# Macaron block around a recurrence on one core: pre-branch statistics one tile ahead, work moved between the places of a step, guide products padded to 128, spare products on TensorE

## Chip, core and metric

One core of a Trainium2 chip. The metric is the device time of the core in microseconds (us). Engines: TensorE (PE in the profile; PEld are its weight loads), VectorE (DVE), ScalarE (ACT), GpSimd (POOL) and SyncE (SP, which issues the transfers).

## What is computed

The input is x of 4 sequences x 1024 time steps x 128 features. In order, with LN a layer norm over the features:

- x = x + 0.5 * FFN(LN(x)), with FFN(u) = T(gelu(T(u, up)), down), T dividing by the root mean square and multiplying by weights that are rounded to -1, 0 and 1 (512 hidden features). Below this is the **pre branch**.
- x = x + the recurrence over LN(x): h(t) = tanh(Wi x(t) + b + Wh h(t-1)), 1024 steps one after the other for 4 sequences at once.
- x = x + 0.5 * FFN(LN(x)), the same FFN: the **post branch**.
- x = x + 0.5 * N(LN(x)). N is an attention layer whose output is added along an axis in such a way that only its layer norm with gain and offset is left to compute here.
- x = x + trajectory(LN(x)): differences between neighbouring times, their length, their direction against 64 guide vectors (softmax), and a weighted mean over 8 times.
- x = x + 0.5 * N(LN(x)) once more.

## The kernel before

**Tiles and places.** A tile is 32 time steps x 4 sequences = 128 rows, so there are 32 tiles (`TILES`) of 32 steps (`STEPS`). The recurrence runs without a pause through all 1024 steps; everything else is put into it by hand. A loop over the round r (from -1 to 31) and the place k (0 to 31) is written out for each engine, and each engine's `turn(r, par, k)` issues its part of step k and the `fill(r, par, k)` of that place. In round r the pre branch works for tile r+1 (counted from 0; in the code the semaphores count n_pre = r+2), the post branch for tile r-1 (n_a), the trajectory for tile r-2 (n_b), the last norm and the store for tile r-3 (n_c). After the last step the remaining stages run by the list of `after_recurrence`.

**A step.** ScalarE writes `HF` (line 383) and `h_near` (line 384), both the tanh of Z, in fp32 and in fp16. TensorE multiplies `h_near` by `wh_low` into ZP (line 881), ScalarE makes `guess` of ZP (line 390), VectorE makes `h_lo` = HF - guess (line 470). Z of the next step is summed from three products of `guess` with the bf16 parts of Wh (line 883) and one of `h_lo` with `wh_low` (line 891). Each of these products has 4 columns. TensorE's order in a turn k is: the ZP product of step k, the three Z products, the `h_lo` product, then `fill` of place k-1. ScalarE's is: `fill(k)`, then guess, HF and h_near of step k+1. VectorE's is: `fill(k)`, then `h_lo` of step k+1. GpSimd runs its fills in order, with no part in the step.

**What waits.** Each engine runs its list in order; a semaphore wait holds up all that stands behind it. `after(engine, name, n)` waits for the n-th result of that name.

**Names used below.** `up` (line 893): eight products of 128 columns, two per 128 hidden features, of the hi and lo halves of the normalised tile, into the banks U0 (the first four) and U1. `down` (line 906): eight products of 128 columns. `gram` (line 913): four products of 256 columns that give the sum of squares. `transpose` (line 921) goes through TensorE with an fp32 identity. `gelu_high` and `gelu_full` (lines 396, 402): ScalarE's gelu of half a bank pair in fp16 and fp32. `g_low` (line 300): GpSimd's rest of the two. `root` (line 309): powers +0.5 and -0.5 on GpSimd (sd, r, rms, mag). `ffn_den`, `ffn_scale`, `normalise`: the steps from sd to `xs`, the operand of the first transpose. `low` (line 497): the lo half from PSUM. Three guide products (line 1003) have 64 stationary columns, three more (line 1028) 64 stationary rows; `th`, `omt`, `rec`, `ex` lie between them.

Of the kernel before, what the change touches and what calls it, by code (L numbers as in the profile page):

```python
# [17 lines left out]
fp16 = mybir.dt.float16  # L18
# [4 lines left out]
P = 128  # L23
# [17 lines left out]
TAIL_DELAY = 6  # L41


def build(nc, x, wup_t, wdown_t, wi_t, wh_t, b_i, b_h, guides, ln_g, ln_b, ident32, ident16, diag_mask,
          window_mats, window_eps, out):
    ctx = ExitStack()
    with ctx:
# [27 lines left out]
        guide_hat = sb("guide_hat", [P, 2, GUIDES], fp16)  # L75
        guide_val = sb("guide_val", [GUIDES, 2, D + 1], fp16)
# [59 lines left out]
        mw, mwg, c1, c2, rsum = (sb(n, [P, 1]) for n in ("mw", "mwg", "c1", "c2", "rsum"))  # L136
# [3 lines left out]
        ex_hi, ex_lo = sb("ex_hi", [GUIDES, P], fp16), sb("ex_lo", [GUIDES, P], fp16)  # L140
# [13 lines left out]
        T, A = TA[:, 0:P], TA[:, 2 * P:2 * P + D + 1]  # L154
# [7 lines left out]
        for n in ("lnbn", "lnmv", "lnve", "lnr", "xn", "xnT", "xnhi", "xnlo", "hT", "x2",  # L162
                  "n1bn", "n1mv", "n1ve", "n1r", "n1u", "n1ug", "n1xb", "x4", "ebn", "emv", "eve", "er", "emb",
                  "shift", "diff", "mag2", "mag", "magc", "irec", "imag", "mw", "mwg", "c1", "unit", "unitT",
# [4 lines left out]
                  "in_x0", "in_x", "in_up", "in_down", "in_id", "in_mask", "in_r", "in_b1", "in_b", "in_g", "in_i16", "in_c", "in_ln",  # L169
                  "split", "abs", "thr_sum", "thr", "tern", "below", "gprep", "gps", "gpe", "ones",  # L170
                  "pconst", "bsplit", "biased", "ones16", "lnready", "passed", "passed_sp"):
# [43 lines left out]
        def _(sp):  # L215
            def moves(r, par, k, only=None):
                _, _, traj, last = stages(r, only)

                n_b, n_c, shifted = r - 1, r - 2, r - 2
                row, col = (r - 3) * P, (r - 3) * D  # L220
                if k == 7 and traj:
                    p = par
                    after(sp, "emb", n_b)
                    sp.sem_inc(S["passed_sp"], 1)
                    after(sp, "diff", shifted)
                    sp.dma_start(emb_before[BATCH:P, :], emb[p][0:P - BATCH, :]).then_inc(S["shift"], 16)
                    if r == 2:
                        sp.dma_start(emb_before[0:BATCH, :], emb[p][0:BATCH, :]).then_inc(S["shift"], 16)
# [18 lines left out]
            for c in range(4):  # L247
                lo, hi = max(c * TILES // 4, 1), (c + 1) * TILES // 4
                sp.dma_start(X[:, lo * D:hi * D].rearrange("p (n d) -> p n d", d=D),
                             x[lo * P:hi * P, :].rearrange("(n p) d -> p n d", p=P)).then_inc(S["in_x"], 16)  # L250
# [21 lines left out]
        def _(pool):  # L272
            nc.gpsimd.memset(p_half[:], 0.5).then_inc(S["pconst"], 1)
            nc.gpsimd.memset(p_mhalf[:], -0.5).then_inc(S["pconst"], 1)
            nc.gpsimd.memset(ones16[:], 1.0).then_inc(S["ones16"], 1)
            pool.wait_ge(S["pconst"], 2)
# [36 lines left out]
            def fill(r, par, k, only=None):  # L313
                pre, first, traj, last = stages(r, only)
                n_pre, n_a, n_b, n_c = r + 2, r, r - 1, r - 2
                if k == 0 and traj:
                    after(pool, "n1u", n_b)
                    nc.gpsimd.tensor_tensor(N1["ug"][:], N1["u"][:], half_g[:], ALU.mult).then_inc(S["n1ug"], 1)
                if k == 1 and pre:
# [3 lines left out]
                if k == 6 and traj:  # L323
                    root(e_r[:], e_mv[:, 2:3], p_mhalf[:], "eve", "er", n_b)
                if k == 8 and last:
                    root(N2["r"][:], N2["mv"][:, 2:3], p_mhalf[:], "n2ve", "n2r", n_c)
                    nc.gpsimd.tensor_tensor(N2["xb"][:], x5[:], half_b[:], ALU.add).then_inc(S["n2xb"], 1)
# [13 lines left out]
                if k == 17:  # L341
                    if pre:
                        root(F["pre"]["rms"][:], F["pre"]["ss"][:], p_half[:, 0:1], "press", "prerms", n_pre)
                    if traj:
                        after(pool, "c1", n_b)
                        nc.gpsimd.tensor_tensor(vn[:], unit[:], c1[:].to_broadcast([P, D]),
                                                ALU.mult).then_inc(S["vn"], 1)
# [788 lines left out]
```

## Time and profile before

| | |
|---|---|
| median of 3 runs | 705.73 us (705.15 to 705.96) |
| the profiled execution | 705.07 us |
| its span, first to last instruction | 703.3 us |
| TensorE busy | 544.0 us (77%), 7139 products |
| VectorE busy | 539.2 us (77%) |
| ScalarE busy | 492.5 us (70%) |
| GpSimd busy | 325.7 us (46%) |

How to read it: busy time is the sum of the durations in the profile. Products overlap in TensorE's pipeline, so a busy TensorE is not one that multiplies all the time. The page gives the shares of engines, and the chain that ended last; the timeline of an engine gives the start and the duration of each instruction, from which the length of a step is read as the distance between two rows of `HF`.

### The profile page before, as it was taken

To read this page: it belongs to the slowest core of one execution; us is meant where nothing else is said; L and a number is where in the kernel's file an instruction comes from. 1 tells how busy PE (TensorE), PEld (TensorE's weight loads), DVE (VectorE), ACT (ScalarE), POOL (GpSimd) and SP (SyncE) were. 2 spreads that over 40 slices of the span, in tenths; PEclk is the share of its full clock that TensorE was granted. 3 is DMA by queue.
4 is the path that set the end of the run, shared out by engine and by line. 5 is a ranking of instruction groups with operands and counts; after the bars stand their busy time and mean duration, and the time that the engine had idled before them with its cause. 6 is when DMAs were issued, how large, how long until landed. Compare 5 with 4: busy or idle time off the path is not lost.

```text
span 703.3 us, 22269 instructions
## 1 busy us (share of the span) xinstructions
PE 544.0 (77%) x7139; PEld 415.1 (59%) x7139; DVE 539.2 (77%) x3208; ACT 492.5 (70%) x3650; POOL 325.7 (46%) x595
## 2 busy tenths in 40 slices
PE   3677888888878888888888888888888888888631
PEld 2455566666665666666666666666666666666410
DVE  5456887777878877787888777788877778887664
ACT  1577777777777777777777777777777777777611
POOL 2244445455544454554444445544454555444332
DMA  7000000000000000000000000000000000000000
GB/s 189 10 2 5 7 5 10 9 10 9 10 5 8 8 10 9 10 9 10 6 6 10 9 10 9 10 9 7 6 10 9 10 9 10 5 11 6 9 9 11
DMA packets 15594, 9.10 MB, mean 13 GB/s; under 512 B 1330, under 2 KB 15348, under 8 KB 15476
## 3 DMA queue, kind: packets, MB, share of 16 engines
q1 hardware_dynamic: 15476, 7.67, 4.1%
q8 instruction: 56, 0.92, 0.5%
q14 instruction: 62, 0.51, 0.2%
HBM read 3.48 MB, written 2.10 MB: 8 GB/s over the span
## 4 chain that ended last, share of the span: by engine, by line
PE 51%; ACT 25%; DVE 14%; issue 5%; DMA 2%; POOL 1%; SPq 1%; POOLq 0%; DVEq 0%
PE U L852 12%; PE ZP L856 10%; PE DN L852 8%; PE Z L852 8%; ACT guess L390 7%; PE TA L923 6%; ACT HF L383 6%; ACT h_near L384 4%; PE TA L852 4%; PE Z L856 4%; DVE h_lo L470 2%; DMA emb_before<-emb 2%; DVE v L709 2%; ACT pre_g_parts L399 2%; ACT v_hi L394 1%
## 5 line engine op out<-in xcount | busy, mean ns | idle before, releaser
L852 PEld LDWEIGHTS Z<-guess,wh_parts 128*128 128x128 bf16 x3069 | 164.8, 106 | 204.2 <-issue 173.8
L390 ACT ACTIVATE guess<-ZP 128x4 f16<-128x4 f32 x1024 | 176.6, 173 | 145.0 <-PE ZP L856 136.8
L856 PE MATMUL ZP<-h_near,wh_low 128*128 128x4 f16 x1023 | 171.7, 168 | 111.6 <-ACT h_near L384 104.4
L470 DVE TENSOR_TENSOR h_lo<-HF,guess 128x4 f16<-128x4 f32 x1024 | 160.9, 157 | 93.8 <-ACT HF L383 86.7
L852 PE MATMUL Z<-guess,wh_parts 128*128 128x4 f16 x3069 | 226.6, 167 | 0.0
L384 ACT ACTIVATE h_near<-Z 128x4 f16<-128x4 f32 x1024 | 173.4, 169 | 0.0
L856 PE MATMUL Z<-h_lo,wh_low 128*128 128x4 f16 x1023 | 168.1, 164 | 1.0 <-DVE h_lo L470 0.3
L383 ACT ACTIVATE HF<-Z 128x4 f32<-128x4 f32 x1024 | 162.0, 158 | 3.0 <-PE Z L856 0.4
L879 PEld LDWEIGHTS <-wh_low 128*128 128x128 f16 x1023 | 137.5, 134 | 19.5 <-issue 11.2
L889 PEld LDWEIGHTS <-wh_low 128*128 128x128 f16 x1023 | 106.5, 104 | 0.0
L311 POOL TENSOR_TENSOR n_r<-n_mv,p_mhalf 128x1 f32<-128x1 f32 x64 | 35.0, 547 | 125.6 <-DVE n_mv L490 125.6
L305 POOL TENSOR_TENSOR pre_g_parts<-pre_g,pre_g_parts 128x256 f16<-128x256 f32 x64 | 43.4, 678 | 25.8 <-ACT pre_g L404 22.2
L305 POOL TENSOR_TENSOR post_g_parts<-post_g,post_g_parts 128x256 f16<-128x256 f32 x64 | 42.9, 670 | 2.6 <-ACT post_g L404 2.5
L311 POOL TENSOR_TENSOR post_rms<-post_ss,p_half 128x1 f32<-128x1 f32 x32 | 17.4, 542 | 49.6 <-DVE post_junk L517 49.6
L852 PE MATMUL U<-down_w,post_g_parts 128*128 128x128 f16 x256 | 37.7, 303 | 1.5 <-POOL post_g_parts L305 1.5
L852 PE MATMUL DN<-down_w,pre_g_parts 128*128 128x128 f16 x256 | 37.6, 302 | 1.6 <-POOL pre_g_parts L305 1.6
L852 PE MATMUL DN<-pre_g_parts 128*128 128x256 f16 x128 | 37.5, 399 | 0.0
L852 PE MATMUL U<-post_g_parts 128*128 128x256 f16 x128 | 37.5, 398 | 0.0
L852 PE MATMUL U<-pre_a_lo,up_w 128*128 128x128 f16 x128 | 36.7, 314 | 0.0
L311 POOL TENSOR_TENSOR e_r<-e_mv,p_mhalf 128x1 f32<-128x1 f32 x32 | 18.5, 578 | 37.7 <-DVE e_mv L484 37.7
L311 POOL TENSOR_TENSOR ln_r<-ln_mv,p_mhalf 128x1 f32<-128x1 f32 x32 | 17.4, 543 | 39.6 <-DVE ln_mv L484 39.6
L852 PE MATMUL U<-pre_a_hi,up_w 128*128 128x128 f16 x128 | 33.8, 291 | 1.5 <-DVE up_w L748 1.5
(194 smaller groups left out, 1389.2 us busy)
## 6 DMA issues: line engine op xcount, KB each, us to landing
result<-X SPq DMA_DIRECT2D x32, 64.0 KB, 1.6
emb_before<-emb SPq DMA_DIRECT2D x32, 62.0 KB
X<-x SPq DMA_DIRECT2D x3, 512.0 KB, 7.1
emb_before<-emb SPq DMA_DIRECT2D x32, 2.0 KB
X<-x SPq DMA_DIRECT2D x1, 448.0 KB, 4.2
w<-w_up_t SPq DMA_DIRECT2D x1, 256.0 KB, 2.9
w<-w_down_t SPq DMA_DIRECT2D x1, 256.0 KB, 3.3
wmats<-window_mats SPq DMA_DIRECT2D x1, 192.0 KB, 5.3
```

The source lines that it names most:

```text
L305: nc.gpsimd.tensor_tensor(f["g_parts"][:, b, 1, :], f["g"][:, half * 256:half * 256 + 256].rearrange("p (b c) -> p b c", b=2), f["g_parts" ...
L311: nc.gpsimd.tensor_tensor(dst, src, exponent, ALU.pow).then_inc(S[made], 1)
L383: nc.scalar.activation(HF[:, cols], Z[par][:, cols], ACT.Tanh).then_inc(h_ready, 1)
L384: nc.scalar.activation(h_near[par][:, cols], Z[par][:, cols], ACT.Tanh).then_inc(near_ready, 1)
L390: nc.scalar.activation(guess[par][:, cols], ZP[:, cols], ACT.Tanh).then_inc(guess_ready, 1)
L399: nc.scalar.activation(F[s]["g_parts"][:, 2 * half:2 * half + 2, 0, :], U[half][:, 0:256].rearrange("p (b c) -> p b c", b=2), ACT.Gelu)
L470: nc.vector.tensor_tensor(h_lo[par][:, cols], HF[:, cols], guess[par][:, cols], ALU.subtract).then_inc(hlo_ready, 1)
L852: return nc.tensor.matmul(dst, stationary, moving, start=start, stop=stop, skip_group_check=True)
L856: return nc.tensor.add_instruction(mybir.InstMatmult(name=nc.get_next_instruction_name(), start_tensor_calc=start, stop_tensor_calc=stop, ...
L879: nc.tensor.ldweights(wh_low[:])
L889: nc.tensor.ldweights(wh_low[:])
L923: nc.tensor.transpose(T, src, id32[:]).then_inc(S[made], 1)
```

## The change

- The pre branch's statistics and its normalised tile `xs` are made one round earlier (for tile r+2 in places 8 to 15), so that its transpose stands in place 3. That transpose goes into the bank DN (`T_pre`) and no longer into TA.
- Work is moved: on TensorE the pre branch's `up` to places 6 and 8, `down` to 11 and 13, `gram` to 14 and 15; post `up` to 10 and 12; biases to 4. ScalarE, VectorE and GpSimd follow. GpSimd's new order is in the diff; `presd` stands in place 12, ahead of `mag`.
- The double wait in front of post `up` goes (its wait for `preg0` moves to the `h_lo` product of place 11). `passed` semaphore increments ahead of VectorE's aggregates go, and `mwg` is folded into `c1`.
- SP: the large copy of the neighbouring rows waits for `emb` alone; the 2 KB copy is issued in place 13 of the round before.
- `guide_hat`, `guide_val` and what lies between have 128 rows and columns, with zeros in the added half.
- `keep_busy`: one product of 384 columns with the loaded `wh_low` into an unused part of a bank, in TensorE's places 2, 5, 9, 16, 20 and 25, which hold no other product now. `spare`: products of 128 columns, 40 before the first operand is waited for, and 14, 14, 28 and 8 in turns 7, 13, 24 and 26 of round -1. Their results are not used.

```diff
+FREE_PLACES = (2, 5, 9, 16, 20, 25)
+HEAD_SPARE = {7: 14, 13: 14, 24: 28, 26: 8}
-        guide_hat = sb("guide_hat", [P, 2, GUIDES], fp16)
-        guide_val = sb("guide_val", [GUIDES, 2, D + 1], fp16)
+        guide_hat = sb("guide_hat", [P, 2, P], fp16)
+        guide_val = sb("guide_val", [P, 2, D + 1], fp16)
-        th, omt, rec, ex = (sb(n, [GUIDES, P]) for n in ("th", "omt", "rec", "ex"))
+        th, omt, rec, ex = (sb(n, [P, P]) for n in ("th", "omt", "rec", "ex"))
-        T, A = TA[:, 0:P], TA[:, 2 * P:2 * P + D + 1]
+        T, A, T_pre = TA[:, 0:P], TA[:, 2 * P:2 * P + D + 1], DN[:, 0:P]
...
 # SP
                 if k == 7 and traj:
-                    after(sp, "diff", shifted)
...
-                    else:
-                        sp.dma_start(emb_before[0:BATCH, :], emb[1 - p][P - BATCH:P, :]).then_inc(S["shift"], 16)
-                if k == 15 and last:
+                if k == 13 and traj and r - 1 < TILES:
+                    after(sp, "diff", n_b)
+                    sp.dma_start(emb_before[0:BATCH, :], emb[par][P - BATCH:P, :]).then_inc(S["shift"], 16)
+                if k == 14 and last:
...
 # GpSimd
+                if k == (23 if r < 0 else 12) and r + 2 < TILES:
+                    root(F["pre"]["sd"][:], F["pre"]["mv"][:, 1:3], p_half[:], "preve", "presd", r + 3)
-                if k == 1 and pre:
+                if k == 1 and r < 0:
                     root(F["pre"]["sd"][:], F["pre"]["mv"][:, 1:3], p_half[:], "preve", "presd", n_pre)
-                if k == 6 and traj:
+                if k == 5 and traj:
                     root(e_r[:], e_mv[:, 2:3], p_mhalf[:], "eve", "er", n_b)
-                if k == 10 and pre:
+                if k == 9 and pre:
                     g_low("pre", n_pre, 0)
-                if k == 11 and last:
+                if k == 10 and last:
                     after(pool, "n2u", n_c)
...
-                if k == 12 and pre:
+                if k == 11 and pre:
                     g_low("pre", n_pre, 1)
-                if k == 14 and traj:
+                if k == 13 and traj:
                     root(mag[:], mag2[:], p_half[:, 0:1], "mag2", "mag", n_b)
-                if k == 15 and first:
+                if k == 14 and first:
                     g_low("post", n_a, 0)
...
 # ScalarE
-                if k == 6 and pre:
-                    high(F["pre"]["a_hi"][:], T, "prexsT", "prea_hi", n_pre)
+                if k == 4 and pre:
+                    high(F["pre"]["a_hi"][:], T_pre, "prexsT", "prea_hi", n_pre)
+                if k == 7 and pre:
+                    gelu_high("pre", n_pre, 0)
...
                 if k == 9 and pre:
-                    gelu_high("pre", n_pre, 0)
+                    gelu_full("pre", n_pre, 0)
...
-                if k == 16 and traj:
+                if k == 15 and traj:
                     after(act, "mag", n_b)
...
 # VectorE
-                dve.sem_inc(S["passed"], 1)
...
+                if k == 8:
+                    if prepared and r >= 0:
+                        stats(fp["bn"][:], tile_of(r + 2), "prebn")
...
+                if k == 14 and prepared and r >= 0:
+                    ffn_den("pre", r + 3)
+                    ffn_scale("pre", r + 3)
+                if k == 15:
+                    if traj:
+                        after(dve, "mag", n_b)
+                        nc.vector.tensor_scalar(magc[:], mag[:], MAG_EPS, None, ALU.max).then_inc(S["magc"], 1)
+                    if prepared and r >= 0:
+                        normalise(fp["xs"][:], tile_of(r + 2), fp["mv"], fp["scale"][:], "prescale", "prexs", r + 3)
...
-                    nc.vector.tensor_tensor(mwg[:], mw[:], igscale[:], ALU.mult).then_inc(S["mwg"], 1)
+                    nc.vector.tensor_scalar(c1[:], mw[:], igscale[:], (1.0 - GUIDE) * LO, ALU.mult,
+                                            ALU.mult).then_inc(S["c1"], 1)
...
-                    if only is None and 0 <= r < TILES - 2:
-                        stats(fp["bn"][:], tile_of(r + 2), "prebn")
...
 # TensorE
+                if k == 11 and r >= 1:
+                    after(pe, "preg0", min(r + 2, TILES))
                 nc.tensor.ldweights(wh_low[:])
                 pe.wait_ge(hlo_ready, r * STEPS + k)
...
-                if k == 5 and pre:
+                if k == 3 and pre:
...
+                    transpose(F["pre"]["xs"][:], "x2" if first else "prexs", r if first else r + 2, "prexsT", T_pre)
+                if k == 6 and pre:
+                    for i in range(4):
+                        up("pre", r + 2, i)
                 if k == 7 and first:
-                    if pre:
-                        after(pe, "prea_lo", r + 2)
                     transpose(F["post"]["xs"][:], "postxs", r, "postxsT")
...
-                    mm(A[0:GUIDES, 0:P], guide_hat[:, 0, :], u_hi[:], True, False)
+                    mm(A[:, 0:P], guide_hat[:, 0, :], u_hi[:], True, False)
...
+            def keep_busy(par):
+                loaded(Z[1 - par][:, P:4 * P], wh_low[:], up_w[:, 0:3 * P], False, False)
+
+            def spare(count, opens=False):
+                for i in range(count):
+                    mm(Z[1][:, P:2 * P], ones16[:], ones16[:], opens and i == 0, False)
+
             def turn(r, par, k):
                 opening = r == 0 and k == 0
+                if r == -1:
+                    spare(HEAD_SPARE.get(k, 0))
...
                     low_step(r, par, k)
+                    if k - 1 in FREE_PLACES:
+                        keep_busy(par)
                 if k:
                     fill(r, par, k - 1)
 
+            pe.wait_ge(S["ones16"], 1)
+            spare(40, True)
             pe.wait_ge(S["in_id"], 16)
```

The rest of VectorE's moves: n1's epsilon goes from place 30 to 31, `x2`'s statistics from 2 to 1, the statistics of `x4` from 5 to 3 and 4, the pre branch's `low` from 6 to 5, `emb` from 7 to 6, the post branch's `low` from 8 to 9, `diff` from 13 to 12, the output sum from 14 to 13; `v`'s weight column is made in place 18, ahead of `u_lo`.

## Rows read from the trace of the kernel before

**Rows 1.** The page: the span, and the chain that ended last by engine.
```profile
span 703.3 us, 22269 instructions
...
PE 51%; ACT 25%; DVE 14%; issue 5%; DMA 2%; POOL 1%; SPq 1%; POOLq 0%; DVEq 0%
```

**Rows 2.** Timeline of ACT, first and last HF of 1024: start us, us, engine, line, operation.
```profile
19.60 0.17 ACT L383 ACTIVATE HF<-Z 128x4 f32<-128x4 f32 x1
...
664.82 0.16 ACT L383 ACTIVATE HF<-Z 128x4 f32<-128x4 f32 x1
```

**Rows 3.** Timeline, one step of tile 14 (place 5), fill work left out.
```profile
305.08 0.16 ACT L383 ACTIVATE HF<-Z 128x4 f32<-128x4 f32 x1
...
305.27 0.16 DVE L470 TENSOR_TENSOR h_lo<-HF,guess 128x4 f16<-128x4 f32 x1
...
305.37 0.16 PE L856 MATMUL ZP<-h_near,wh_low 128*128 128x4 f16 x1 [0.33 <-ACT h_near L384]
...
305.48 0.16 PE L856 MATMUL Z<-h_lo,wh_low 128*128 128x4 f16 x1
...
305.68 0.16 ACT L383 ACTIVATE HF<-Z 128x4 f32<-128x4 f32 x1
```

**Rows 4.** Timeline of ACT, HF at places 0, 1, 16, 18 to 21, 26, 27, 32 of tile 14.
```profile
301.94 0.16 ACT L383 ACTIVATE HF<-Z 128x4 f32<-128x4 f32 x1
302.62 0.16 ACT L383 ACTIVATE HF<-Z 128x4 f32<-128x4 f32 x1
...
311.98 0.16 ACT L383 ACTIVATE HF<-Z 128x4 f32<-128x4 f32 x1
...
313.36 0.16 ACT L383 ACTIVATE HF<-Z 128x4 f32<-128x4 f32 x1
313.97 0.16 ACT L383 ACTIVATE HF<-Z 128x4 f32<-128x4 f32 x1
314.60 0.16 ACT L383 ACTIVATE HF<-Z 128x4 f32<-128x4 f32 x1
315.28 0.16 ACT L383 ACTIVATE HF<-Z 128x4 f32<-128x4 f32 x1
...
318.31 0.16 ACT L383 ACTIVATE HF<-Z 128x4 f32<-128x4 f32 x1
318.94 0.16 ACT L383 ACTIVATE HF<-Z 128x4 f32<-128x4 f32 x1
...
322.05 0.16 ACT L383 ACTIVATE HF<-Z 128x4 f32<-128x4 f32 x1
```

**Rows 5.** Timeline of DVE around HF 311.98 (place 16), with what ended its idle time.
```profile
312.02 0.15 DVE L629 TENSOR_SCALAR magc<-mag 128x1 f32<-128x1 f32 x1 [0.29 <-POOL mag L311]
```

**Rows 6.** Timeline of PE, the ZP product behind three guide products (place 20).
```profile
314.95 0.18 PE L856 MATMUL ZP<-h_near,wh_low 128*128 128x4 f16 x1
```

**Rows 7.** Timeline of PE, three of four products of an `up` half (place 11).
```profile
309.42 0.27 PE L852 MATMUL U<-post_a_hi,up_w 128*128 128x128 f16 x1
309.48 0.31 PE L852 MATMUL U<-post_a_lo,up_w 128*128 128x128 f16 x1
...
309.69 0.31 PE L852 MATMUL U<-post_a_lo,up_w 128*128 128x128 f16 x1
```

**Rows 8.** Stretches: us, PE, PEld, DVE, ACT, POOL busy, granted clock, DMA share, GB/s.
```profile
300.00:322.00 22.00, 18.14 (x243) 13.84 (x243) 18.19 (x112) 16.51 (x125) 10.18 (x19) 1.00 0.03 8
```

**Rows 9.** Timeline of ACT, a gelu, the guess and HF behind it (place 9).
```profile
307.94 0.39 ACT L399 ACTIVATE pre_g_parts<-U 128x256 f16<-128x256 f32 x1
308.22 0.17 ACT L390 ACTIVATE guess<-ZP 128x4 f16<-128x4 f32 x1
308.31 0.16 ACT L383 ACTIVATE HF<-Z 128x4 f32<-128x4 f32 x1
```

**Rows 10.** Groups by line, GpSimd: busy us, mean ns, idle before.
```profile
L305 POOL TENSOR_TENSOR pre_g_parts<-pre_g,pre_g_parts 128x256 f16<-128x256 f32 x64 | 43.4, 678 | 25.8 <-ACT pre_g L404 22.2
```

**Rows 11.** Timeline of PE in the head: the first `up` product.
```profile
8.30 0.29 PE L852 MATMUL U<-pre_a_hi,up_w 128*128 128x128 f16 x1 [1.51 <-DVE up_w L748]
```

More of the change, by code:

```diff
@@ L163, in build @@
                   "n1bn", "n1mv", "n1ve", "n1r", "n1u", "n1ug", "n1xb", "x4", "ebn", "emv", "eve", "er", "emb",
-                  "shift", "diff", "mag2", "mag", "magc", "irec", "imag", "mw", "mwg", "c1", "unit", "unitT",
+                  "shift", "diff", "mag2", "mag", "magc", "irec", "imag", "mw", "c1", "unit", "unitT",
                   "uhi", "ulo", "dots", "th", "omt", "rec0", "rec1", "ex", "exhi", "exlo", "infl", "rsum", "c2",
@@ L556, in fill @@
+                if k == 1 and first:
+                    after(dve, "hT", n_a)
+                    nc.vector.tensor_tensor(x2[pa][:], DN[:, 0:P], x1[pa][:], ALU.add).then_inc(S["x2"], 1)
+                    after(dve, "x2", n_a)
+                    stats(fa["bn"][:], x2[pa][:], "postbn")
                 if k == 2:
                     if first:
-                        after(dve, "x2", n_a)
-                        stats(fa["bn"][:], x2[pa][:], "postbn")
+                        aggr(fa["mv"][:, 0:2], fa["bn"][:], "postbn", "postmv", n_a)
@@ L623, in fill @@
                     nc.vector.tensor_tensor(diff[:], emb[pb][:], emb_before[:], ALU.subtract).then_inc(S["diff"], 1)
-                if k == 14 and last:
+                if k == 13 and last:
                     after(dve, "n2ug", n_c)
                     nc.vector.tensor_tensor(tile_of(r - 3), N2["ug"][:], N2["xb"][:], ALU.add).then_inc(S["x6"], 1)
-                if k == 15 and traj:
-                    after(dve, "mag", n_b)
-                    nc.vector.tensor_scalar(magc[:], mag[:], MAG_EPS, None, ALU.max).then_inc(S["magc"], 1)
-                    after(dve, "magc", n_b)
-                    nc.vector.reciprocal(irec[:], magc[:]).then_inc(S["irec"], 1)
+                if k == 14 and prepared and r >= 0:
+                    ffn_den("pre", r + 3)
+                    ffn_scale("pre", r + 3)
@@ new lines, in fill @@
+                if k == 15:
+                    if traj:
+                        after(dve, "mag", n_b)
+                        nc.vector.tensor_scalar(magc[:], mag[:], MAG_EPS, None, ALU.max).then_inc(S["magc"], 1)
+                    if prepared and r >= 0:
+                        normalise(fp["xs"][:], tile_of(r + 2), fp["mv"], fp["scale"][:], "prescale", "prexs", r + 3)
+                    if traj:
+                        after(dve, "magc", n_b)
+                        nc.vector.reciprocal(irec[:], magc[:]).then_inc(S["irec"], 1)
@@ L664, in fill @@
                     c = slice(half * P // 2, (half + 1) * P // 2)
-                    after(dve, "omt", n_b)
+                    after(dve, "vn" if half else "omt", n_b)
                     nc.vector.reciprocal(rec[:, c], omt[:, c]).then_inc(S[f"rec{half}"], 1)
@@ L974, in fill @@
                         up("pre", r + 2, i)
-                if k == 8 and pre:
-                    for i in (2, 3, 4, 5):
-                        up("pre", r + 2, i)
-                if k == 9 and pre:
-                    for i in (6, 7):
-                        up("pre", r + 2, i)
-                if k == 11 and first:
+                if k == 10 and first:
+                    if r == TILES:
+                        after(pe, "preg0", r)
                     for i in range(4):
                         up("post", r, i)
-                if k == 12 and pre:
+                if k == 11 and pre:
```

207 lines of the change are left out of this document (104 added, 103 removed).

## The prediction

> **What bounds the kernel now.** I read the page first: span and chain [rows 1]. TensorE, ScalarE and VectorE share the chain, 51, 25 and 14%, so no engine is simply full: they hand a result round. The timeline shows the ring. The 1024 tanh into HF begin at 19.60 and end with the one at 664.82 [rows 2]: a head of 19.6 us, 645.2 us for 1023 steps, a tail of 38.5. In one step [rows 3] the `h_lo` product starts 0.20 before the next HF, ZP starts 0.29 behind HF, and the `h_lo` product at 0.40. That one also waits for VectorE: `h_lo` starts 0.19 behind HF, lasts 0.16, and 0.05 later the product starts. So two paths end at nearly the same time, through h_near, ZP and three products, and through VectorE. VectorE has some 0.02 to spare; whatever in its `fill` ends later lengthens the step.
>
> Next, the distance between HF rows [rows 4]. From place 21 to 26 five steps take 3.03, so a **plain step** is 0.606, and 1023 of them 619.9. The other 25.3 us are long steps. The tile takes 20.11, against 32 x 0.606 = 19.39: 0.72 too much, 23.0 in 32 tiles; 2.3 are left for the first tiles and for irregular steps. Of the 0.72 place 0 has 0.07, places 16 and 17 together 0.17, place 20 0.07, places 19 and 26 0.024 each; the remaining 0.36 is spread over the others, places 7, 8 and 29 above all.
>
> Last, the clock. The column of the granted clock reads 1.00 [rows 8], but products of 128 columns start 0.105 apart (two in 0.21 [rows 7]): 1.2 columns per ns, the lower of TensorE's two levels (1.2 and 2.4 GHz). I go by the spacing. Even the dense places 8 to 16 of every tile, where this row stands, have not lifted it. The Trainium skill (TensorE: Matmul & The Clock Gate, Part 1: The HAM clock gate) calls the lower level the default and says that activity releases it; the spacing agrees with the first half, no row here shows the second.
>
> **The change part by part.**
>
> *VectorE's long places.* At place 16 VectorE stands until `mag` comes, 0.04 behind HF [rows 5], with all its list and `h_lo` behind it. Now `diff`, the square and `mag` are a place earlier, and `magc` keeps its place: the wait goes. In place 17 `mwg` and one operand fewer stand behind `imag`. In place 0 `v_lo` came late because v was finished behind two other operations and the statistics stood ahead; v is now first and the statistics are gone. The fills of places 2, 5 and 6 each lose one operation. I count the pre branch's seven moved operations at nothing: the fills of places 8, 9, 10, 14 and 15 hold one or two others each, and a step has room for 0.606 less the 0.16 of `h_lo` [rows 3]; without that cover seven times 0.16 or more, over 1.1 us a tile. What stays late: `u_lo` in fill 18 and the two operations of fill 25, that is the 0.024 at place 19 and at place 26.
>
> *TensorE's long places.* Behind three guide products ZP starts 0.35 after its HF (314.60 to 314.95 [rows 4, 6]) and not 0.29. These are the only products with a stationary operand narrower than 128; three ordinary ones fit in the 0.49 between the `h_lo` product and ZP. At width 128 the 0.07 of place 20 goes, and as much at place 29. Place 8 had a transpose behind a double wait and then two products; now each has a place of its own. The 384 columns of `keep_busy` last 0.32 at 1.2 columns per ns and lie in the same 0.49, in places with nothing else: nothing; uncovered they would cost 6 x 0.32 x 32 = 61 us.
>
> *The first gelu, place 7.* It waits for four products that are issued in the same turn as the HF before it; ScalarE then holds guess and HF behind the gelu. By rows 7 the fourth product ends 0.27 + 0.31 = 0.58 after the first starts, 0.61 after the `h_lo` product, 0.41 after HF. The gelu starts 0.04 later, guess 0.28 behind it, HF 0.09 behind that [rows 9]: 0.82 instead of 0.606. So **+0.2 per tile at the lower level**. With columns at half the time (0.053 for 128) the four end 0.21 sooner: 0 to 0.03.
>
> *The clock.* 40 products of 128 columns, some 4.3 us without a gap, run before TensorE's first operand arrives, then more fill the head's waits, and `keep_busy` the emptier places. If that lifts the level and holds it, columns cost half; the long places that TensorE causes go. In a plain step just one latency follows the clock, `h_lo` product to HF; ZP and its three products gain nothing, since `h_lo` arrives when they do. The 4-column product lasts 0.16 [rows 3], of which columns are 0.003. How much of the rest follows the clock no row shows: nothing, or half of it all (0.08 a step, 82 us). Half of it all is unlikely, as reading operands and signalling are in it (0.05 from VectorE's end to the product's start [rows 3] is signalling alone). The fixed part varied by 0.02 between the head's first product of 128 columns and the loop's (0.29 and 0.27 [rows 7, 11]); nearest to that I take **0.015 a step**, ends 0 and 0.035 for the range. The same page (Single matmul latency) has (219 + N)/1.2 and (398 + N)/2.4 ns at the two levels; the estimate for N = 4 is 18 ns, 3 us below my sum, while rows 3 have 0.16 where its lower level gives 0.186.
>
> *Queues.* SP: the large copy loses a wait and the small one in front of `diff`; the small one now waits for `diff` in place 13, with only the store of place 14 behind it, which has 25 places until the next copy. GpSimd: `presd` comes between the second low half and `mag`; vn goes ahead of `prerms`, which VectorE reads two places later. From the end of the gelu in place 9 (0.39 long [rows 9]; I take 0.52 behind HF) GpSimd has two low halves, `n2ug`, `presd` and `mag`; at 0.68 each [rows 10] 3.4 us, and until `magc` there are 6 x 0.606 + 0.27 - 0.52 = 3.4. It just fits.
>
> *Head.* The first `up` product, at 8.30, had waited for its weights [rows 11]; 14 spare products now stand between that wait and it, and 14 more between the halves of `down`. At 0.107 up to 3.0, some 0.3 of them under GpSimd's second half: **+2.7** at the lower level. At the upper one half of that, less 0.9 or so for head products with half the columns: **+0.5**. The 28 and the 8 lie under the norm's chain on VectorE and GpSimd; without it up to 3.9.
>
> *Tail.* Latencies of VectorE and GpSimd; fewer small operations, at most 1 us off: I take 0.
>
> **Sum, upper level.** 1023 x (0.606 - 0.015) = 604.6; long steps 0.10 a tile (place 7 0.03, place 26 0.024 + 0.015, as VectorE's time there does not shrink, smaller ones 0.03) 3.2; irregular 2.3: 610.1, so 35.1 less than 645.2. With the head +0.5: 705.07 - 34.6 = 670.5 for the profiled execution. The median was 0.66 above it: **671**.
>
> **Rivals.**
> *A, the spare products change nothing* (the change doesn't do what it says): the lower level stays. 619.9 + 32 x (0.20 + 0.05) + 2.3 = 630.2, 15.0 less; head +2.7: 692.8, with the 0.66 **693**. For it: the dense places never lifted the level. Against: nothing in the trace is as dense as 40 products without a gap.
> *B, the level goes up and down*: half of the time at each, halfway between A and the forecast: **682**. For it: from place 29 to 31 TensorE has, but for one product of 128 columns, only its 4-column ones. The skill's page (A second HAM failure mode: psum-queue depth-cycling) tells of a kernel whose short idle times between groups of products made the clock swing between both levels; by it the result is this one.
> *C, slower: GpSimd becomes the bound at place 15.* If `mag` comes later than its readers can bear (ScalarE's mw has about 0.15 to spare), every further 0.1 lengthens every tile by 0.1. At the lower level it decides from 0.4 per tile (12.5 / 31): 0.7 late gives 0.55 x 31 = 17 over A, **710**. For it: the sum above has no slack. Against: a low half is among the longest of the five.
>
> **How the numbers follow.** Forecast 0.66, A 0.20, B 0.09, C 0.05. The range reaches from the forecast with 0.035 a step, 671 - 20 = 651, and a tail 1 us and a head a little shorter, 648, to A with a head or a GpSimd wait 4 to 5 us dearer, 698. The forecast with 0 a step is 686 and lies inside. A measurement tells 0.2% (1.4 us) from no change: faster 0.95 (forecast, A, B); C mostly slower, 0.04; 0.01 between.
>
> **What would show it.** Products of 128 columns 0.055 apart in the loop: upper level; 0.105: A. Plain steps of 0.59 or 0.606. HF rows: places 0, 16, 17, 20, 29 plain; place 7 at 0.8 in A. HF of the first step near 20.1 or 22.3. `magc` no longer idle for `mag`. Wrong would be: plain steps below 0.57 (most of a product's latency follows the clock), or VectorE's `h_lo` late in places 8 to 15.

## The result, and the profile after

The changed kernel takes 694.27 us (median of 4 runs, 693.83 to 694.94); the kernel before took 705.44 (4 runs, 705.14 to 705.96) on the same chip. The ratio is 0.9842, 95% interval [0.9825, 0.9859]: 11.2 us faster. The forecast was 671, 23 us too low, though the measured time lies in its range (648 to 698); rival A, "the spare products change nothing", gave 693. The profiled execution took 694.94, its span is 693.2.

The page of the changed kernel, answering to [rows 1]: the granted clock in 40 slices, and the chain by engine.

```profile
PEclk7555555555555555555555555555555555555555
...
PE 77%; ACT 15%; issue 3%; DVE 3%; POOL 1%; DMA 0%; POOLq 0%; SPq 0%
```

TensorE has risen from 51 to 77% of the chain, and that is no loss: `keep_busy` fills its pauses, so the chain walked back along TensorE meets little idle time there (with the head's spare products out it is 76%, with `keep_busy` out too 61%). The row to read is PEclk: half speed from the second slice to the last.

The ring, answering to [rows 2] (timeline of ACT, first and last HF):

```profile
21.82 0.17 ACT L391 ACTIVATE HF<-Z 128x4 f32<-128x4 f32 x1
...
656.50 0.16 ACT L391 ACTIVATE HF<-Z 128x4 f32<-128x4 f32 x1
```

So the head has grown from 19.60 to 21.82 (+2.2), the 1023 steps have shrunk from 645.2 to 634.7 (-10.5), and the tail (693.2 - 656.5) from 38.5 to 36.7 (-1.8): together -10.1, the difference of the two spans.

The clock by stretch, answering to [rows 8] (stretch, length; busy time and instructions of PE, PEld, DVE, ACT and POOL; granted clock, share of the transfers, GB/s):

```profile
4.00:7.00 3.00, 1.63 (x20) 1.34 (x17) 2.56 (x9) 0.28 (x1) 0.10 (x1) 1.00 0.81 221
...
12.00:20.00 8.00, 8.00 (x65) 7.18 (x63) 2.67 (x13) 0.28 (x1) 2.03 (x4) 0.50 0.65 155
21.00:24.00 3.00, 1.35 (x18) 0.83 (x17) 1.41 (x8) 1.45 (x12) 0.00 (x0) 1.00 0.00 0
...
300.00:322.00 22.00, 20.05 (x257) 14.11 (x249) 17.98 (x109) 16.45 (x125) 11.25 (x20) 0.50 0.03 8
```

The first stretch begins under the last of the 40 products: the upper level (2.4 GHz) is granted there, and from 7.4 to 12 it is the lower one (1.2 GHz, granted clock 0.50). Then the spare products keep TensorE busy for all of the 8 us from 12 to 20; behind them the upper level is granted again, while the first steps already run. From 26 to 36 it is the lower level (0.50, TensorE busy for 7.82 of 10 us), and in the middle of the kernel too, although TensorE is busy for 20.05 of 22 us. It was lifted twice, and not held.

The plain step at the upper level (ACT, HF inside the second raised stretch) is the most telling row:

```profile
23.75 0.16 ACT L391 ACTIVATE HF<-Z 128x4 f32<-128x4 f32 x1
24.36 0.16 ACT L391 ACTIVATE HF<-Z 128x4 f32<-128x4 f32 x1
```

0.61 from one to the next, as at the lower level below. (Here the column alone gives the level; a raised stretch whose products bear it out stands with the experiments.) The tile of [rows 4] after the change (ACT, HF at places 0, 1, 2; 7, 8, 9; 13, 14; 16, 18; 20):

```profile
300.32 0.16 ACT L391 ACTIVATE HF<-Z 128x4 f32<-128x4 f32 x1
300.93 0.16 ACT L391 ACTIVATE HF<-Z 128x4 f32<-128x4 f32 x1
301.60 0.16 ACT L391 ACTIVATE HF<-Z 128x4 f32<-128x4 f32 x1
...
304.64 0.16 ACT L391 ACTIVATE HF<-Z 128x4 f32<-128x4 f32 x1
305.42 0.18 ACT L391 ACTIVATE HF<-Z 128x4 f32<-128x4 f32 x1
306.05 0.16 ACT L391 ACTIVATE HF<-Z 128x4 f32<-128x4 f32 x1
...
308.48 0.16 ACT L391 ACTIVATE HF<-Z 128x4 f32<-128x4 f32 x1
309.17 0.17 ACT L391 ACTIVATE HF<-Z 128x4 f32<-128x4 f32 x1
...
310.39 0.16 ACT L391 ACTIVATE HF<-Z 128x4 f32<-128x4 f32 x1
311.61 0.16 ACT L391 ACTIVATE HF<-Z 128x4 f32<-128x4 f32 x1
...
312.85 0.16 ACT L391 ACTIVATE HF<-Z 128x4 f32<-128x4 f32 x1
```

Places 0, 16, 17 and 20, which had 0.06 to 0.10 too much, take 0.61 (16 and 17 together 1.22; place 20 by the medians). Long are now place 1 (0.67), place 7 (0.78), its follower 8 (0.63), and place 13 (0.69). Medians over tiles 3 to 29, taken from all HF rows to the nanosecond, against 0.607: place 1 +0.059, 7 +0.178, 8 +0.024, 13 +0.077, 14 +0.009, 19 and 26 +0.025 each; the other 25 are plain.

Why these three are long. **Place 7**, answering to [rows 7] and [rows 9]: the first and the fourth `up` product (PE), and ScalarE's gelu and guess behind them.

```profile
304.46 0.27 PE L877 MATMUL U<-pre_a_hi,up_w 128*128 128x128 f16 x1
...
304.74 0.31 PE L877 MATMUL U<-pre_a_lo,up_w 128*128 128x128 f16 x1
```

```profile
305.08 0.38 ACT L407 ACTIVATE pre_g_parts<-U 128x256 f16<-128x256 f32 x1 [0.21 <-PE U L877]
305.37 0.17 ACT L398 ACTIVATE guess<-ZP 128x4 f16<-128x4 f32 x1
```

The fourth ends at 305.05, the gelu starts at 305.08, guess stands behind it: the order of events and nearly the size that the prediction gave.

**Place 13** (timelines of DVE, POOL, ACT): `diff` beside GpSimd's second low half, and the square that waits for it.

```profile
308.14 0.63 DVE L644 TENSOR_TENSOR diff<-emb,emb_before 128x128 f32<-128x128 f32 x1
```

```profile
307.95 0.67 POOL L307 TENSOR_TENSOR pre_g_parts<-pre_g,pre_g_parts 128x256 f16<-128x256 f32 x1
```

```profile
308.81 0.31 ACT L434 ACTIVATE sq_junk<-diff 128x128 f32<-128x128 f32 x1
```

The low half ends at 308.62, `diff` at 308.77, the square starts at 308.81; unhindered it would have started behind h_near (308.55), by estimate 0.05 later, at 308.60.

**Place 1** (POOL, then DVE): n1's root starts only after its epsilon, which the change put in place 31, and n_u waits for it with `h_lo` behind.

```profile
300.21 0.68 POOL L313 TENSOR_TENSOR n_r<-n_mv,p_mhalf 128x1 f32<-128x1 f32 x1 [1.17 <-DVE n_mv L497]
```

```profile
300.93 0.35 DVE L502 TENSOR_SCALAR n_u<-x,n_mv,n_r 128x128 f32<-128x128 f32 x1 [0.25 <-POOL n_r L313]
```

What the prediction wanted gone is gone: `magc` no longer waits for `mag` [rows 5], and behind the three products of place 19, now 128 wide, ZP starts 0.29 behind its HF (312.85), not 0.35 [rows 6].

```profile
310.06 0.14 DVE L654 TENSOR_SCALAR magc<-mag 128x1 f32<-128x1 f32 x1
```

```profile
313.14 0.16 PE L881 MATMUL ZP<-h_near,wh_low 128*128 128x4 f16 x1
```

In the head, answering to [rows 11], 14 spare products stand between the wait for the weights and the first `up` (9.52, before 8.30), 14 between the halves of `down` (from 12.17), and 28 ahead of the transpose (from 16.23). These 28 are not quite free: the transpose starts at 19.19, 0.34 after its operand xn is done; without the head's spare products it is 0.05.

```profile
8.05 1.68 PE L877 MATMUL Z<-ones 128*128 128x128 bf16 x14 [1.49 <-DVE up_w L772]
9.52 0.31 PE L877 MATMUL U<-pre_a_hi,up_w 128*128 128x128 f16 x1
```

### The profile page after: what moved, and what is told of

Same layout as the page of the kernel before. It is cut to its first block, busy times and chain, and to the rows that moved or that the text cites. A ratio compares the mean times of both kernels' runs of the same rounds, so it can differ in the third digit from the quotient of the medians.

```text
span 693.2 us, 22291 instructions
## 1 busy us (share of the span) xinstructions
PE 602.1 (87%) x7435; PEld 418.0 (60%) x7243; DVE 534.0 (77%) x3176; ACT 486.7 (70%) x3650; POOL 329.2 (47%) x597
## 4 chain that ended last, share of the span: by engine, by line
PE 77%; ACT 15%; issue 3%; DVE 3%; POOL 1%; DMA 0%; POOLq 0%; SPq 0%
PE U L877 16%; PE ZP L881 15%; PE Z L881 13%; PE Z L877 12%; PE DN L877 8%; ACT guess L398 5%; PE TA L877 5%; ACT HF L391 3%; PE TA L950 3%; ACT h_near L392 3%; ACT pre_g_parts L407 2%; PE DN L950 1%; PE ZP L877 1%; ACT pre_a_hi L402 1%; DMA w<-w_up_t 0%
## 5 line engine op out<-in xcount | busy, mean ns | idle before, releaser
L877 PEld LDWEIGHTS Z<-guess,wh_parts 128*128 128x128 bf16 x3069 | 161.3, 105 | 219.9 <-issue 179.7
L478 DVE TENSOR_TENSOR h_lo<-HF,guess 128x4 f16<-128x4 f32 x1024 | 164.9, 161 | 107.1 <-ACT HF L391 86.8
L881 PE MATMUL ZP<-h_near,wh_low 128*128 128x4 f16 x1023 | 167.9, 164 | 53.2 <-ACT h_near L392 49.0
L392 ACT ACTIVATE h_near<-Z 128x4 f16<-128x4 f32 x1024 | 176.1, 172 | 0.0
L904 PEld LDWEIGHTS <-wh_low 128*128 128x128 f16 x1023 | 141.2, 138 | 8.0
L916 PEld LDWEIGHTS <-wh_low 128*128 128x128 f16 x1023 | 106.5, 104 | 0.0
L881 PE MATMUL Z<-up_w,wh_low 128*128 128x384 f16 x192 | 91.7, 478 | 0.0
L313 POOL TENSOR_TENSOR n_r<-n_mv,p_mhalf 128x1 f32<-128x1 f32 x64 | 39.1, 611 | 84.5 <-DVE n_mv L497 84.5
L502 DVE TENSOR_SCALAR n_u<-x,n_mv,n_r 128x128 f32<-128x128 f32 x64 | 27.3, 427 | 10.2 <-POOL n_r L313 10.1
L694 DVE RECIPROCAL rec<-omt 128x64 f32<-128x64 f32 x64 | 34.6, 543 | 0.0
```

What stands on the lines that cost most here:

```text
L313: nc.gpsimd.tensor_tensor(dst, src, exponent, ALU.pow).then_inc(S[made], 1)
L392: nc.scalar.activation(h_near[par][:, cols], Z[par][:, cols], ACT.Tanh).then_inc(near_ready, 1)
L478: nc.vector.tensor_tensor(h_lo[par][:, cols], HF[:, cols], guess[par][:, cols], ALU.subtract).then_inc(hlo_ready, 1)
L694: nc.vector.reciprocal(rec[:, c], omt[:, c]).then_inc(S[f"rec{half}"], 1)
L877: return nc.tensor.matmul(dst, stationary, moving, start=start, stop=stop, skip_group_check=True)
L881: return nc.tensor.add_instruction(mybir.InstMatmult(name=nc.get_next_instruction_name(), start_tensor_calc=start, stop_tensor_calc=stop, ...
```

## The experiments

Each ran beside the kernel before on the same chip, whose median was 704.92 to 705.35; an interval is that of the ratio.

### The spare products out, in the head and everywhere

```diff
-HEAD_SPARE = {7: 14, 13: 14, 24: 28, 26: 8}
+HEAD_SPARE = {}
-            spare(40, True)
```
and, in the second kernel, `FREE_PLACES = ()` as well.

> The changed kernel without the spare products of the head (the 40 and the 14, 14, 28 and 8); keep_busy stays. Theory (the spare products buy nothing, their place in the head is paid for): first HF at 19.5 to 19.9 instead of 21.82, 1023 steps in 634.7 as in the changed kernel, so about 2.1 less: 692.1 us. Rival (the dense head gives back in faster head products and first steps what it takes): 694 or more, with a later first HF or longer first steps.

> The changed kernel without any spare product, in the head or in the loop. Theory (keep_busy lies beside other work and does nothing to the clock): the same as without the head's alone, 692.1 us within 0.5, granted clock 0.50 throughout the loop in both. Rival (keep_busy helps, by the clock or otherwise): 694 or more. Rival (keep_busy delays a product behind it): under 691.

Measured: 691.85 us without the head's (0.9812 [0.9799, 0.9826]), 691.45 without any (0.9806 [0.9793, 0.9820]). The first HF of the first of them (ACT), and a window of it:

```profile
19.20 0.17 ACT L391 ACTIVATE HF<-Z 128x4 f32<-128x4 f32 x1
```

```profile
300.00:322.00 22.00, 20.27 (x253) 13.81 (x247) 18.19 (x114) 16.59 (x127) 11.38 (x21) 1.00 0.03 8
```

The head's spare products cost 2.4 us of time and 2.6 of the head, `keep_busy` 0.4 of time, which is too little to tell from none (the intervals overlap); neither buys anything, for the 1023 steps take 634.4 and 633.8 (634.7 with them). The expected "0.50 throughout" can't be read in the column: the first kernel's shows 1.00, as the kernel before did [rows 8], yet in it products of 128 columns start 0.11 apart (PE), the spacing of the lower level; the second's shows 0.50 from 300 to 322 with the same spacing.

```profile
301.84 0.31 PE L877 MATMUL U<-pre_a_hi,up_w 128*128 128x128 f16 x1
301.94 0.31 PE L877 MATMUL U<-pre_a_lo,up_w 128*128 128x128 f16 x1
```

The second kernel has a raised stretch all the same, behind the dense places of an early tile and with no spare product in it (window; the same four `down` products of the post branch there and a tile later, PE; HF at places 19 and 20 there, ACT):

```profile
50.00:53.00 3.00, 1.61 (x32) 1.21 (x31) 1.62 (x11) 2.28 (x17) 1.22 (x2) 1.00 0.03 8
```

```profile
51.27 0.39 PE L877 MATMUL U<-down_w,post_g_parts 128*128 128x128 f16 x4
...
70.93 0.59 PE L877 MATMUL U<-down_w,post_g_parts 128*128 128x128 f16 x4
```

```profile
51.45 0.16 ACT L391 ACTIVATE HF<-Z 128x4 f32<-128x4 f32 x1
52.06 0.16 ACT L391 ACTIVATE HF<-Z 128x4 f32<-128x4 f32 x1
```

So the loop's own work lifts the level now and then: once here, once or twice in three later kernels without spare products, and never to stay. In all six such stretches of the traces (one is in a kernel with spare products) places 17 to 21 take 0.605 to 0.609: a plain step takes what it takes at the lower level, and only place 19 loses its 0.024.

### The padding alone, the moves alone

The kernel before with `guide_hat`, `guide_val`, `th`, `omt`, `rec`, `ex` and their halves at 128; then the changed kernel without spare products and with the 64-wide ones:

```diff
-                    mm(A[0:GUIDES, 0:P], guide_hat[:, 0, :], u_hi[:], True, False)
+                    mm(A[:, 0:P], guide_hat[:, 0, :], u_hi[:], True, False)
...
```

> The kernel before with its guide operands padded to 128 and nothing else. Theory (three products with a 64-wide operand delay the ZP product behind them): places 20 and 29 lose their 0.077 and 0.059, about 4 us over 30 tiles: 701.4 us. Rival (these places are long for another reason, a late operand): 705.4, places 20 and 29 as long as before.

> The changed kernel without spare products and with the 64-wide operands of before in the products of places 19 and 28: the moved work alone. Theory (the 64-wide products cost 0.077 at place 20 and 0.059 at place 29 in either arrangement): 4.2 more than without spare products alone, 695.6 us. Rival (in the new arrangement these places have room): 692 or less.

Measured: 700.96 us (0.9941 [0.9929, 0.9954]) and 695.37 (0.9863 [0.9850, 0.9876]), both as the theory had it. In the first, ZP behind the wide products starts 0.29 behind its HF (ACT, then PE):

```profile
312.86 0.16 ACT L385 ACTIVATE HF<-Z 128x4 f32<-128x4 f32 x1
```

```profile
313.15 0.17 PE L859 MATMUL ZP<-h_near,wh_low 128*128 128x4 f16 x1
```

So the change is a sum of three: padding -4.2, moved work -9.6, spare products +2.8. The two first together are -13.7 (691.45 against 705.17), so they add; with +2.8 that is the -11.2 seen, within 0.3, the difference of the kernels before beside which they ran (705.44 and 705.17).

### TensorE without pauses

```diff
-FREE_PLACES = (2, 5, 9, 16, 20, 25)
+FREE_PLACES = tuple(k for k in range(32) if k != 28)
...
                         keep_busy(par)
+                        keep_busy(par)
```

> The changed kernel with two keep_busy products (768 columns) in every place but one, so that TensorE hardly ever pauses; what they write is not used. What it tells apart: the plain step at either level. Theory (a plain step doesn't follow the level): if the granted clock goes to 1.00 and stays, plain steps of 0.607 with products of 384 columns 0.16 apart, long steps where fill work comes on top, 690 to 730 us. The prediction's term (0.015 a step): plain steps of 0.59 there. If the granted clock stays at 0.50 even so: steps of 0.8 and more, over 850 us, and the term stays untested.

Measured: 735.35 us (1.0429 [1.0410, 1.0448], 2 runs). Now the upper level is held, from 47 us to the last steps (window, then HF at places 28 and 29 of a tile, then two `xn` products, PE):

```profile
300.00:322.00 22.00, 21.31 (x294) 13.25 (x231) 16.93 (x105) 15.55 (x121) 10.50 (x20) 1.00 0.03 8
```

```profile
337.14 0.16 ACT L391 ACTIVATE HF<-Z 128x4 f32<-128x4 f32 x1
337.75 0.16 ACT L391 ACTIVATE HF<-Z 128x4 f32<-128x4 f32 x1
```

```profile
336.67 0.22 PE L877 MATMUL Z<-xn_lo,wi_parts 128*128 128x128 f16 x1
336.73 0.22 PE L877 MATMUL Z<-xn_hi,wi_parts 128*128 128x128 f16 x1
```

Here the column of 1.00 is borne out by the spacing, 0.06 for 128 columns, half of the other. And the plain step takes 0.61 (medians of places 0, 3, 6, 28 to 31: 0.607). The term by which the forecast stood, 0.015 a step, is 0: from the start of the `h_lo` product to HF the median is 0.201 over 180 plain steps here, and 0.201 over 771 of the changed kernel at the lower level. What the denser work costs elsewhere (steps of up to 0.90) is the price of holding the level this way.

### Three moves, each against one long place

```diff
-                if k == 6 and pre:
+                if k == (6 if r < 0 else 5) and pre:
                     for i in range(4):
                         up("pre", r + 2, i)
```
(`keep_busy` goes to place 6); n1's statistics ahead of `rsum` in place 29 and its epsilon behind the aggregate in place 30; and
```diff
-                if k == 12 and traj:
+                if k == 11 and traj:
                     after(dve, "shift", 32 * n_b)
```

> The changed kernel with the pre branch's first four up products in place 5 instead of 6 (in the rounds from 0 on), and keep_busy in place 6 instead of 5. Theory (place 7 is long because ScalarE's gelu waits for products that TensorE issues in the same turn): places 7 and 8 lose 0.178 and 0.024, 31 times: 6.3 less than the changed kernel, 688.0 us; all of it at the lower level. Rival (the long place moves to 6 or 5, since four products behind a fill delay ZP, or the gelu beside the h_near of its own step costs the same there): 694.

> The changed kernel with n1's statistics ahead of rsum in place 29 and its epsilon back in place 30, behind the aggregate. Theory (place 1 is long because n1's root starts only in place 31 and n_u waits for it): place 1 loses its 0.059, 31 times, 1.8: 692.5 us. Rival (three operations in place 30 delay h_lo there, or v_lo and the guess operand come late in place 0): place 30, 31 or 0 takes the 0.059 over, 694.

> The changed kernel with diff in place 11 instead of 12. Theory (place 13 is long because ScalarE's square waits for diff, which lasts 0.63 beside a low half on GpSimd): places 13 and 14 lose 0.077 and 0.009, place 12 gains up to 0.02: 1.9 to 2.6 less, 692.0 us. Rival (the copy of the neighbouring rows has not landed by place 11): VectorE stands there, place 11 or 12 is over 0.7 long, 694 or more. Rival (the square itself is what is long): place 13 stays at 0.685.

> The three moves together (up in place 5, n1's order, diff in place 11) without any spare product. Theory (they are separate places, so the gains add up): 691.4 - 6.3 - 1.8 - 2.4 = 680.9 us, only places 12, 19 and 26 over 0.61. Rival (they collide): 684 or more.

Measured: 694.29 (0.9850 [0.9836, 0.9863]), 692.51 (0.9822 [0.9809, 0.9836]), 695.35 (0.9861 [0.9848, 0.9874]) and, together without spare products, 692.30 (0.9820 [0.9807, 0.9834]). Against their kernel before, run beside them, these are 10.7, 12.5, 9.7 and 12.7 us less, where the changed kernel has 11.2 and the one without spare products 13.7. So the first and the third gave nothing (0.5 and 1.5 worse), the second 1.3, and the three together cost 1.0; the intervals of each pair overlap. Every long place did go, and in each case another came:

- `up` in place 5: place 7 is near plain (0.613), but place 6 takes 0.825. `low` of the hi half ends only at 303.87 on VectorE; the first product starts at 303.93, and ZP, due at 304.15 (HF 303.86 + 0.29), at 304.33 (PE):

```profile
303.93 0.29 PE L877 MATMUL U<-pre_a_hi,up_w 128*128 128x128 f16 x1
...
304.33 0.21 PE L881 MATMUL ZP<-h_near,wh_low 128*128 128x4 f16 x1
```

- n1's order: place 1 plain, place 31 +0.034 (three operations in 30 put `h_lo` late). Of the 1.3 gained, 0.8 are the 0.025 a tile that is left and 0.5 the tail, so the median of 692.51 is near the theory's 692.5 in part by luck. The profiled execution is 3.1 us shorter than the changed kernel's, and 1.3 of that is the head (first HF at 20.55 and not 21.82). That is the level and not the move: here the upper level covers the first 14 spare products and the first `up` products, and `up` starts at 8.71. In the changed kernel's execution the same 14 ran at the lower level (1.68, `up` at 9.52, the rows of the head above); the first HF at 20.86 with `diff` in place 11 and at 21.59 with `up` in place 5 divide in the same way (PE, n1's order):

```profile
7.92 0.95 PE L876 MATMUL Z<-ones 128*128 128x128 bf16 x14 [1.53 <-DVE up_w L771]
```

- `diff` in place 11: places 13 and 14 plain, place 16 +0.124. Beside `diff` GpSimd's n_ug takes 0.59 instead of 0.46, and the low half of the post branch starts 0.20 behind the HF of its place instead of 0.02; it then stands in the way of `xs` in place 15, and irec and `h_lo` stand behind that (POOL, then DVE):

```profile
308.94 0.66 POOL L307 TENSOR_TENSOR post_g_parts<-post_g,post_g_parts 128x256 f16<-128x256 f32 x1
```

```profile
309.07 0.62 DVE L502 TENSOR_SCALAR pre_xs<-X,pre_mv,pre_scale 128x128 f32<-128x128 f32 x1
...
309.69 0.14 DVE L478 TENSOR_TENSOR h_lo<-HF,guess 128x4 f16<-128x4 f32 x1
```

This is the mechanism of rival C, GpSimd late at place 15, by another door. So each move made one operand come in time and another late: `low` ahead of `up`, `h_lo` of place 31, the low half ahead of `xs`.

### Taken apart again

```diff
-                if k == 3 and pre:
+                if k == 2 and pre:
...
                     transpose(F["pre"]["xs"][:], "x2" if first else "prexs", r if first else r + 2, "prexsT", T_pre)
...
-                if k == (23 if r < 0 else 12) and r + 2 < TILES:
+                if k == (23 if r < 0 else 20) and r + 2 < TILES:
                     root(F["pre"]["sd"][:], F["pre"]["mv"][:, 1:3], p_half[:], "preve", "presd", r + 3)
...
-                if k == 6 and last:
+                if k == 7 and last:
+                    if traj:
+                        after(pool, "emb", n_b)
                     after(pool, "x5", n_c)
```

The first kernel takes the transpose and what hangs on it alone. The second takes all but the last hunk, and with it the moves of `diff`, of the pre branch's den, scale and `xs` and of n1's aggregate and epsilon that its expectation lists. The third adds the last hunk, and makes `xs` in place 0 of the next round and not in place 24; these parts of the diff are left out above.

> The changed kernel without spare products, with the transpose in place 2, hi in 3, low in 4 and up in 5, and nothing else moved. Theory (place 7 was long for the four products issued in its own turn): places 7 and 8 plain, 6.3 less: 685.2 us. Rival (VectorE's four operations in places 4 and 5 delay h_lo there): over 687, places 4 to 6 long.

> The changed kernel without spare products, and the long places taken apart again after the three moves that gave nothing: the pre branch's transpose in place 2 (its hi half in place 3, its low in place 4), so that up in place 5 has no wait; diff in place 11 with GpSimd's presd moved from ahead of mag to place 20 and VectorE's den, scale and normalised tile to places 23 and 24; n1's aggregate in place 29 and its epsilon in place 30. Theory (each long place is one late operand, and the three earlier moves failed because each put another operation late): places 1, 7, 8, 13, 14 and 16 plain, 0.347 a tile over 31 tiles, 10.8 less than without spare products: 680.7 us, first HF near 19.2. Rival (VectorE or GpSimd is full here, the time only moves to other places): 686 or more.

> The rearranged kernel with two more moves: GpSimd's xb of the last norm waits for emb and stands behind it (it had run beside VectorE's emb, which then took 0.48 instead of 0.33), and the pre branch's normalised tile in place 0 of the next round instead of place 24. Theory (VectorE's 128-column operation doesn't run while GpSimd works through one; each of the two long places left is such a pair or one operation too many): place 7 (0.718) and place 25 (0.694) plain, place 26 back to 0.63, so about 5.5 less than 687.1: 681.5 us. Rival (normalising in place 0 delays h_lo of place 1 or GpSimd's ug): place 1 or 2 takes the gain of place 25 over, 684.

Measured: 688.39 us (0.9765 [0.9752, 0.9778]), 687.13 (0.9746 [0.9733, 0.9760]), and **683.01** (0.9685 [0.9672, 0.9698]), 22.3 less than before and 11.3 less than the changed kernel. The first two fell short of their expectation by 3.2 and 6.4 us. In both place 7 takes 0.718, 0.111 too much (3.4 us over 31 tiles): GpSimd's n_xb, which stands behind e_r and so came later with the epsilon of `emb`'s norm in place 5, ran beside VectorE's `emb` (POOL, then DVE, second kernel). In the second place 25 takes 0.694 (2.7 us): with `xs` in VectorE's fill of place 24, `h_lo` starts 0.28 behind HF and not 0.19.

```profile
299.80 0.52 POOL L329 TENSOR_TENSOR n_xb<-x,half_b 128x128 f32<-128x128 f32 x1
```

```profile
299.92 0.48 DVE L502 TENSOR_SCALAR emb<-x,e_mv,e_r 128x128 f32<-128x128 f32 x1
```

With n_xb behind `emb` that takes 0.34 and place 7 is plain; with `xs` in place 0 so is place 25. In the third kernel all medians are 0.607 but places 19 and 26 (+0.024 each). The two moves ran together, so their shares are read from the places, not from runs. The third kernel's remaining 1.5 us to the expectation are three tiles in which `diff`, now in place 11, waits for the copy of the neighbouring rows (0.29 to 0.61), then lasts 0.53 to 0.77, and the step takes 1.13 to 1.22 (3 x 0.6 = 1.7), one of them (DVE):

```profile
419.08 0.53 DVE L650 TENSOR_TENSOR diff<-emb,emb_before 128x128 f32<-128x128 f32 x1 [0.61 <-DMA emb_before<-emb]
```

## Why the prediction was wrong, and where it was right

**Two steps failed.** The larger is the term "0.015 a step": a plain step takes 0.607 at either level. The other is "If that lifts the level and holds it": the level was lifted twice and fell each time. Against the forecast's 610.1 us for the 1023 steps 634.7 were measured, 24.6 more. Of these 1023 x (0.607 - 0.591) = 16.4 are plain steps, 15.3 of them the term; a held level would not have saved them. Long steps are 0.40 a tile and not 0.10, 12.7 against 3.2, so 9.5: 5.5 in places 7 and 8, where the level would have counted, 4.6 in places 1, 13 and 14, which the forecast did not have, less 0.6 elsewhere. Irregular ones have fallen from 2.3 to about 1. The head gives 1.7 more than forecast, the tail 1.8 less: 670.5 + 24.6 + 1.7 - 1.8 = 695.0, the profiled 694.94.

- *The clock.* The level was lifted for a stretch by the 40 products and for another behind the head's dense work, and fell in the loop, where `keep_busy` keeps TensorE busy for 20.05 of 22 us. I had weighed the 40 products without a gap as the thing that the trace of before could not show, and took the lifting for the holding. The Trainium skill (TensorE: Matmul & The Clock Gate, Part 1: The HAM clock gate) describes both directions, and this trace has both: up behind 8.00 busy of 8.00 us (12 to 20), down behind 1.35 of 3.00 (21 to 24).
- *What a held level would have been worth.* Shown by the kernel without pauses and by the raised stretches without spare products: nothing in a plain step. The sentence that `h_lo` product to HF follows the clock is wrong with it, and so is the other estimate, 18 ns. I took 0.015 from a spread of 0.02 between two first products in different surroundings, [rows 7] against [rows 11], which was no evidence on the clock. Nor was the 0.16 of [rows 3]: the profile models the end of a product, and gives 0.164 at both levels. With 0 the forecast is 686, as its text said; held, the level could have paid in place 7 and its follower, about 6 us by estimate, and 0.7 in place 19. The 6 is from the 0.055 spacing, and no raised stretch has a place 7 without two `keep_busy` products beside it.
- *Rival A* was the case: 692.8 for the profiled execution, 694.94 measured. That the sum is so near is partly luck: the steps came out 4.5 longer, the head and the tail 0.5 and 1.8 shorter. Its place 7, +0.2, measured 0.178 (and 0.024 behind it). Its head, +2.7, measured 2.2 (2.6 against the kernel without the head's spare products). Its tail, 0, measured -1.8; the runs show that this comes from the moved work (36.6 with the moves alone, 38.5 with the padding alone).
- *Right as told:* places 0, 16, 17, 20 and 29; `magc` without its wait; u_lo and fill 25 still late by 0.024; the products of width 64 as cause of 0.07 at place 20 (the padding alone, -4.2 us).
- *Missed:* places 1 and 13, 0.136 a tile, 4.4 us. For place 1 I followed what the change puts ahead of n1's epsilon for `v`, not what waits behind it on GpSimd. For place 13 I moved `diff` and the low halves each in its own list, and did not lay the lists of VectorE and GpSimd beside each other.
- *Rival C* did not occur in the change (`mag` came in time, and with 0.2 to spare), but it decided an experiment. *Rival B* did not occur: the level did go up and down, but over the whole kernel the mean granted clock is 0.508, where halfway would be 0.75.

## What to carry to other kernels

Before counting on the upper level of TensorE, ask which intervals of the critical ring are columns: in this chain of 4-column products `h_lo` product to HF takes 0.201 us at either level, and the spare products only added to the head. Lay the lists of VectorE and GpSimd side by side in time before moving either: of the long places left here, 13 was an operation of one behind one of the other, 1 a wait moved a place later, and 7 a gelu behind products of its own turn. A move that frees one place has to be followed to the next operand that is late; three obvious moves together gave nothing until that was done.

## What the runs showed of the chip that I had not expected

- **VectorE and GpSimd take turns, in part.** In the changed kernel three operations of 128 columns that start on VectorE while a low half runs on GpSimd end at a fixed distance behind it, whatever they last alone (0.28 to 0.34): n_u 0.08 in 28 tiles, `xs` 0.08 in 29, `diff` 0.15 in 30. The rows of place 13 above are one such pair, `xs` in the run with `diff` in place 11 another (308.94 + 0.66 = 309.60; it ends at 309.69). These wait for the whole of the low half. Not every pair does: the output sum X<-n_ug,n_xb starts inside pre_sd, a power of 128x2 that lasts 0.75, and takes 0.28 in 27 tiles, as it does alone. And in the other direction n_ug takes 0.13 more beside a `diff` of 0.28, so a wait for the whole is not shown there. The Trainium skill (SBUF — State Buffer, SBUF: two separate sides) calls it an exclusive lock held for the full instruction; the trace agrees for the low halves and not for pre_sd beside X.
- **Products with a 64-wide stationary operand** (64 columns in place 19, 64 rows in place 28) among 128-wide ones make the step in which three of them stand 0.06 to 0.08 longer, in either arrangement of the work (place 20 before +0.077, with the moves alone +0.075; place 29 +0.059 and +0.055).
- **The column of the granted clock** reads 1.00 in executions whose spacing (0.107 for 128 columns) is that of the lower level (the kernel before, and the one without the head's spare products), so the spacing has to be read beside it.
